# Attention block: query chunks outermost, scores in four pieces of 32 stationary columns

## The diff under test

The loop goes over chunks of 512 queries and, inside a chunk, over the 16 heads: 64 units, one score tile and about one maximum tile per slot, and the values of four tiles together as a batch, at least six slots later. Each maximum tile and each score tile is now four matmuls of 32 stationary columns, which write 32 partitions each of the same bank; maxima use 72 rows, scores 75, values 128 as before, so all three use the same tiling of 128 x 32. VectorE reduces two full maximum tiles in one instruction. A unit's keys and queries are loaded by two DMAs, its maxima are turned by VectorE and put in place by four small DMAs. The head sums are normalised without turning them (`spread_sums`, a matmul that copies each head's sum to its eight rows) and moved by DMA; the output stages of the first three chunks stand at fixed slots inside the loop.

```diff
+    UNITS = [(c, h) for c in range(NC) for h in range(H)]
+    SIZE = [BC * (c + 1) for c, h in UNITS]
+    BATCH = BC
+    S_RING, T_RING, Q_RING, P_RING, M_RING = 4, 3, 8, 16, 4
+    LEAD = (16, 20, 24, 28)
+    LAG = 6
+    COL = 32
...
+            for u in range(Q_RING):
+                load_unit(u)
+            sp.dma_start(wout_sb[:], woutT).then_inc(tail_loaded, 16)
+            sp.dma_start(bias_sb[:], ffn_bias.rearrange("(o e) -> o e", o=1).broadcast_to([BT, E])).then_inc(tail_loaded, 16)
+            sp.dma_start(x_sb[:], x.rearrange("(b p) e -> p b e", p=BT)).then_inc(tail_loaded, 16)
...
-                pe.matmul(bank[:, 0:w], q_aug[0:PAD, b, i * BT:(i + 1) * BT],
-                          k_aug[0:PAD, b, c * CW:c * CW + w], start=True, stop=True).then_inc(s_ready[b], 1)
...
-                pe.matmul(t_bank[(b * NT + u) % T_RING][:, o:CW], k_aug[:, b, j * BT:(j + 1) * BT],
-                          q_aug[:, b, c * CW + o:(c + 1) * CW], start=True, stop=True).then_inc(t_ready[b], 1)
...
+            def max_tile(i):
+                u = UNIT_OF[i]
+                c, h = UNITS[u]
+                k = i - F[u]
+                if k == 0:
+                    pe.wait_ge(unit_loaded[u % Q_RING], UNIT_LOAD * (u // Q_RING + 1))
+                if i >= S_RING:
+                    pe.wait_ge(s_reduced, REDUCED[i - S_RING])
+                cc, r = k // BC, k % BC
+                w = CW if cc < c else (r + 1) * BT
+                keys = k_aug[0:ROWS, h, cc * CW:cc * CW + w]
+                for m in range(0, BT, COL):
+                    mm = pe.matmul(s_bank[i % S_RING][m:m + COL, 0:w], q_aug[0:ROWS, u % Q_RING, r * BT + m:r * BT + m + COL],
+                                   keys, start=True, stop=True)
+                mm.then_inc(s_ready, 1)
+
+            def score_tile(g):
...
+                if j == 0:
+                    pe.wait_ge(max_loaded[u % Q_RING], MAX_LOAD * (u // Q_RING + 1))
+                o = max(j - BC * c, 0) * BT
+                bank = claim(BANK_T[g])
+                for m in range(0, BT, COL):
+                    mm = pe.matmul(bank[m:m + COL, o:CW], k_aug[0:MAXED, h, j * BT + m:j * BT + m + COL],
+                                   q_aug[0:MAXED, u % Q_RING, o:CW], start=True, stop=True)
+                mm.then_inc(t_ready, 1)
+
+            def value_batch(n):
...
+                pe.wait_ge(t_exped, (n + 1) * BATCH)
+                if last:
+                    pe.wait_ge(masked, u + 1)
+                for g in range(n * BATCH, (n + 1) * BATCH):
+                    j = g - F[u]
+                    for q in range(max(j - BC * c, 0), BC):
+                        p = g % P_RING * CW + q * BT
+                        mm = pe.matmul(o_bank[q * VW:(q + 1) * VW, 0:BT], v_head[:, v_slot(h), j, :], probs[:, p:p + BT],
+                                       start=j == 0 and h % 3 == 0,
+                                       stop=j == BC * c + q and (h % 3 == 2 or h == H - 1))
+                mm.then_inc(p_used, 1)
...
+            def claim(n):
+
+                if n >= T_RING:
+                    kind, i = BANKS[n - T_RING]
+                    taken = {"t": t_exped, "q": rest_ready, "k": rest_ready, "v": values_copied, "spread": inverted,
+                             "attend": z_ready, "y": y_copied, "f": ffn_rounded}[kind]
+                    pe.wait_ge(taken, i + 1)
+                return t_bank[n % T_RING]
...
+            pe.wait_ge(preset, 6)
             pe.wait_ge(tail_loaded, 64)
+            for g in SLOTS:
+                if 0 <= g < NT:
+                    score_tile(g)
...
+                for i in range(S_UP_TO[g - 1], S_UP_TO[g]):
+                    max_tile(i)
+                if g in PV_AT:
+                    value_batch(PV_AT[g])
...
+            def reduce_pair(i):
+                u = UNIT_OF[i]
+                k = i - F[u]
+                cc, r, b = k // BC, k % BC, i % S_RING
+                scores = s_all[:, b * CW:(b + 2) * CW].rearrange("p (a t) -> p a t", a=2)
+                dve.wait_ge(s_ready, i + 2)
+                dve.tensor_reduce(tile_max[:, u % M_RING, r:r + 2, cc], scores, AX.X, ALU.max).then_inc(s_reduced, 1)
```

More of the change, by code:

```diff
@@ L34, in postln_block_kernel @@
     ROWS = PARTS * PARTS * D
-    PAD = 96
-    AUG = 128
-    BELOW = ROWS // 32 * 32
+    MAXED = ROWS + PARTS
     VW = 32
-    HW = D + 1
+    SUM = 3 * D
     SCALE = 1.0 / 8.0
     EPS = 1e-5
+    ONES = 1.0019378662109375
+    COL = 32
     assert L == 64 and ROWS == 72
[L45 to L82, removed]
+    UNITS = [(c, h) for c in range(NC) for h in range(H)]
+    NU = len(UNITS)
+    SIZE = [BC * (c + 1) for c, h in UNITS]
+    F = [sum(SIZE[:u]) for u in range(NU + 1)]
@@ new lines, in postln_block_kernel @@
+    NT = F[NU]
+    UNIT_OF = [u for u in range(NU) for _ in range(SIZE[u])]
+    BATCH = BC
+    TRIPLETS = [(c, t) for c in range(NC) for t in range(6)]
+    LAST_UNIT = [c * H + min(3 * t + 2, H - 1) for c, t in TRIPLETS]
+    S_RING, T_RING, Q_RING, P_RING, M_RING = 4, 3, 8, 16, 4
+    LEAD = (16, 20, 24, 28)
+    LAG = 6
+    START = -4
+    S_UP_TO = {START - 1: 0}
+    for g in range(START, 0):
+        S_UP_TO[g] = F[g - START + 1]
+    for g in range(NT):
+        S_UP_TO[g] = min(NT, max(S_UP_TO[g - 1], (g + 1 + LEAD[UNITS[UNIT_OF[g]][0]]) // 2 * 2))
@@ new lines, in postln_block_kernel @@
+    ENDING = 40
+    for g in range(NT, NT + ENDING):
+        S_UP_TO[g] = NT
+    SLOTS = range(START, NT + ENDING)
+    S_LAST_AT = [min(g for g in SLOTS if S_UP_TO[g] >= F[u + 1]) for u in range(NU)]
+    TURN_AFTER = [min(NT, F[u + 1] + 4) - 1 for u in range(NU)]
+    REDUCED = []
+    for u, (c, h) in enumerate(UNITS):
+        for k in range(SIZE[u]):
+            REDUCED.append((REDUCED[F[u] - 1] if u else 0) + (k // 2 + 1 if k < BC * c else 2 * c + k - BC * c + 1))
+    PV_AT = {BATCH * n + BATCH - 1 + LAG: n for n in range(NT // BATCH)}
@@ new lines, in postln_block_kernel @@
+    ATTEND_AT = {SUMS_AT[6 * c + 5] + 14: c for c in range(NC - 1)}
+    N1 = ATTEND_AT and max(ATTEND_AT) + 6
+    TURN_Y_AT = {N1 + 16 + 4 * c: c for c in range(NC - 1)}
+    LINEAR_AT = {N1 + 22 + 4 * c: c for c in range(NC - 1)}
+    N2 = N1 + 44
+    BANKS = [("q", 0), ("k", 1), ("v", 0)]
+    BANK_T, BANK_PROJECT, BANK_V, BANK_SPREAD, BANK_ATTEND, BANK_Y, BANK_F = {}, {0: 0, 1: 1}, {0: 2}, {}, {}, {}, {}
+    for g in SLOTS:
+        if 0 <= g < NT:
+            BANK_T[g] = len(BANKS)
+            BANKS.append(("t", g))
+        if g in PROJECT_AT:
+            BANK_PROJECT[PROJECT_AT[g]] = len(BANKS)
+            BANKS.append(("q", PROJECT_AT[g]))
+        if g in VALUES_AT:
+            BANK_V[VALUES_AT[g]] = len(BANKS)
+            BANKS.append(("v", VALUES_AT[g]))
+        if g in SPREAD_AT:
+            BANK_SPREAD[SPREAD_AT[g]] = len(BANKS)
+            BANKS.append(("spread", SPREAD_AT[g]))
+        if g in ATTEND_AT:
+            BANK_ATTEND[ATTEND_AT[g]] = len(BANKS)
+            BANKS.append(("attend", ATTEND_AT[g]))
+        if g in TURN_Y_AT:
+            BANK_Y[TURN_Y_AT[g]] = len(BANKS)
+            BANKS.append(("y", TURN_Y_AT[g]))
+        if g in LINEAR_AT:
+            BANK_F[LINEAR_AT[g]] = len(BANKS)
+            BANKS.append(("f", LINEAR_AT[g]))
@@ L84, in postln_block_kernel, with v_slot, v_before @@
+    for kind, table in (("attend", BANK_ATTEND), ("y", BANK_Y), ("f", BANK_F)):
+        table[NC - 1] = len(BANKS)
+        BANKS.append((kind, NC - 1))
+    def v_slot(h):
+        return 3 if h == H - 1 else h % 3
+    def v_before(u):
+        before = [w for w in range(u) if v_slot(UNITS[w][1]) == v_slot(UNITS[u][1])]
+        return before[-1] if before else None
     with ExitStack() as ctx:
@@ L132, in postln_block_kernel @@
         y_b = sb("y_b", [BT, NB, E], bf16)
-        y_t = sb("y_t", [E, NC, CW], bf16)
+        y_t = sb("y_t", [E, 2, CW], bf16)
         f_h = sb("f_h", [BT, NB, E], f16)
@@ L260, in store_parts @@
+            for c in range(1, NC):
+                sp.dma_start(xT_sb[:, tiles_of(c)], xT[:, tiles_of(c)]).then_inc(xT_loaded[c], 16)
             def store_parts(n):
                 c, is_k = n // 2, n % 2
-                cs = slice(c * CW, (c + 1) * CW)
-                dst, src, done = (k_dram, k_parts, k_stored) if is_k else (q_dram, q_parts, q_stored)
                 sp.wait_ge(third_part, n + 1)
[L265 to L275, removed]
@@ new lines, in load_max, with move_heads @@
+            def load_max(u):
+                s, m = u % Q_RING, u % M_RING
+                sp.wait_ge(max_turned, u + 1)
+                if u >= Q_RING:
+                    sp.wait_ge(t_ready, F[u - Q_RING + 1])
+                to = q_aug[ROWS:MAXED, s, :].rearrange("p (r g a) -> p r g a", r=BC, a=VW)
+                for g in range(4):
+                    sp.dma_start(to[:, :, g, :], max_rows[g * VW:g * VW + PARTS * BC, m, :]).then_inc(max_loaded[s], 16)
+            def move_heads(n):
+                c, t = TRIPLETS[n]
```

(192 more changed lines are left out.)

825 lines of the change are left out of this document (284 added, 541 removed).

## The program it belongs to

```python
Q = (hidden_states @ Wq.T).reshape(b, t, h, d)
latent_k = hidden_states @ Wk_down.T
latent_v = hidden_states @ Wv_down.T
q_lat = jnp.einsum('bthd,hdl->bthl', Q, q_to_latent)
logits = jnp.einsum('bthl,bsl->bhts', q_lat, latent_k) / math.sqrt(l)
logits = jnp.where(causal[None, None], logits, jnp.float32(-1e+30))
attn = jax.nn.softmax(logits, axis=-1)
ctx_lat = jnp.einsum('bhts,bsl->bhtl', attn, latent_v)
heads = jnp.einsum('bhtl,hld->bthd', ctx_lat, v_up)
out = heads.reshape(b, t, h * d) @ Wout.T
# the block
x = _layernorm(x + attention(x))
x = _layernorm(x + ffn(x))     # fp8 rounding, matmul with weight.T, + bias
```

## Where the time went without the edit

| | |
|---|---|
| median of three runs | 513.78 us (513.67 to 514.24) |
| span of the profiled execution | 513.5 us |
| TensorE busy | 478.3 us (93%), 3488 matmuls |
| VectorE busy | 400.3 us (78%) |
| ScalarE busy | 340.0 us (66%) |
| GpSimd busy | 113.2 us (22%) |
| mean granted TensorE clock | 0.951 of full speed |
| chain that ended last | TensorE 87%: values 30%, scores 28%, maxima 23% of the span |

### Profiler output for the unedited kernel

One profiled execution on the slowest core, in us unless ns is written; L12 is line 12 of the kernel. 1 busy time (PEld: TensorE's weight loads), 2 busy tenths in 40 slices (PEclk: granted clock), 3 DMA queues, 4 the chain that ended last, 5 costly groups with the idle time before them and its releaser, 6 DMA issues.

```text
span 513.5 us, 10370 instructions
## 1 busy us (share of the span) xinstructions
PE 478.3 (93%) x3488; PEld 188.2 (37%) x3488; DVE 400.3 (78%) x1060; ACT 340.0 (66%) x737; POOL 113.2 (22%) x374
## 2 busy tenths in 40 slices
PE   5589999999999999999999999999999999988950
PEld 2343334343424342433333343434343424335630
DVE  4789888888888888888888788888888888833466
ACT  3500676767667667676776677677667766777796
POOL 8020121211212121212121222212131212131141
PEclk9775799999999999999999999999999999999975
DMA  4543010101010101010010101010101010000003
GB/s 125 177 136 97 1 47 3 47 2 47 2 46 1 46 1 44 3 32 15 7 40 6 40 1 46 1 46 1 46 2 46 2 48 2 1 2 1 3 1 82
DMA packets 10810, 16.63 MB, mean 32 GB/s; under 512 B 1729, under 2 KB 7809, under 8 KB 10785
## 3 DMA queue, kind: packets, MB, share of 16 engines
q1 hardware_dynamic: 10417, 15.08, 9.5%
q0 software_dynamic: 368, 1.25, 1.0%
HBM read 11.93 MB, written 4.19 MB: 31 GB/s over the span
## 4 chain that ended last, share of the span: by engine, by line
PE 87%; DVE 4%; ACT 4%; DMA 2%; issue 1%; SPq 1%; ACTq 0%; DVEq 0%
PE o_bank L674 30%; PE t_bank L648 28%; PE s_bank L636 23%; DVE tile_max L879 2%; PE s_bank L759 1%; ACT y L552 1%; PE t_bank L612 1%; ACT probs L477 1%; PE misc L683 1%; DVE masked_scores L876 1%; PE o_bank L759 1%; DVE rest L854 1%; DMA xT_sb<-in_xT 1%; ACT z L552 1%; PE misc L690 1%
## 5 line engine op out<-in xcount | busy, mean ns | idle before, releaser
L477 ACT ACTIVATE probs<-t_bank 128x512 f32<-128x512 f32 (+3 forms) x640 | 299.5, 536 | 126.5 <-PE t_bank L648 123.2
L879 DVE TENSOR_REDUCE tile_max<-s_bank 128x1 f32<-128x512 f32 x384 | 251.3, 686 | 36.0 <-PE s_bank L636 33.5
L636 PE MATMUL s_bank<-k_aug,q_aug 96*128 96x512 bf16 (+3 forms) x640 | 226.5, 363 | 8.8 <-DMA q_aug<-q_parts_dram 6.5
L648 PE MATMUL t_bank<-q_aug,k_aug 128*128 128x512 bf16 (+3 forms) x640 | 215.9, 353 | 3.9 <-ACT probs L477 3.5
L674 PE MATMUL o_bank<-probs,v_head 128*32 128x128 f32 (+3 forms) x1740 | 163.4, 425 | 0.0
L876 DVE CUSTOM_DVE_ANT_0 masked_scores<-s_bank,mask 128x128 f32<-128x128 f32 (+3 forms) x256 | 122.1, 486 | 34.9 <-PE s_bank L636 34.9
L395 POOL TENSOR_SCALAR_AFFINE_SELECT probs<-probs 128x128 f32<-128x128 f32 x256 | 73.4, 294 | 304.7 <-ACT probs L477 302.1
L648 PEld LDWEIGHTS t_bank<-q_aug,k_aug 128*128 128x128 bf16 x640 | 60.6, 98 | 160.3 <-ACT probs L477 90.7
L636 PEld LDWEIGHTS s_bank<-k_aug,q_aug 96*128 96x128 bf16 x640 | 63.3, 99 | 71.9 <-DVE tile_max L876 17.1
L674 PEld LDWEIGHTS o_bank<-probs,v_head 128*32 128x32 f32 x1740 | 44.7, 108 | 52.4 <-ACT probs L477 27.3
L876 DVE DVE_READ_ACCUMULATOR2_ANT tile_max<- 128x1 f32 x256 | 21.5, 84 | 0.0
(11 more groups left out here) (120 smaller groups left out, 177.3 us busy)
## 6 DMA issues: line engine op xcount, KB each, us to landing
k_aug<-k_parts_dram SPq DMA_DIRECT2D x15, 288.0 KB
q_aug<-q_parts_dram SPq DMA_DIRECT2D x45, 96.0 KB
q_parts_dram<-q_parts SPq DMA_DIRECT2D x4, 384.0 KB, 2.9
k_parts_dram<-k_parts SPq DMA_DIRECT2D x4, 384.0 KB, 3.2
xT_sb<-in_xT SPq DMA_DIRECT2D x4, 256.0 KB, 4.8
x_sb<-in_x POOLq DMA_DIRECT2D x1, 1024.0 KB, 8.5
out<-z SPq DMA_DIRECT2D x4, 256.0 KB, 2.5
k_aug<-k_parts_dram SPq DMA_DIRECT2D x4, 72.0 KB
```

The lines of the kernel that those rows point to most:

```text
L477: act.activation(probs[:, (b * NG + n) % P_RING, col + o:col + CW], t_bank[(b * NT + u) % T_RING][:, o:CW], ACT.Exp).then_inc(t_exped[b], 1)
L636: pe.matmul(bank[:, 0:w], q_aug[0:PAD, b, i * BT:(i + 1) * BT], k_aug[0:PAD, b, c * CW:c * CW + w], start=True, stop=True).then_inc(s_read ...
L648: pe.matmul(t_bank[(b * NT + u) % T_RING][:, o:CW], k_aug[:, b, j * BT:(j + 1) * BT], q_aug[:, b, c * CW + o:(c + 1) * CW], start=True, st ...
L879: ins = dve.tensor_reduce(top, scores, AX.X, ALU.max)
```

## Expected

The prediction took TensorE to bound the kernel: 16 heads at 24.3 us are 389 us, plus some 60 us for start and tail gives 449, taken as 444 us for a little overlap; range 420 to 474 us.

## Timing with the edit

Change in run time: +24.1%.

The changed kernel takes 638.73 us (median of four runs, 635.03 to 640.53) against 513.76 us: 1.241 times the time before, with a 95% interval of 1.236 to 1.245, that is 125 us more. Its profiled execution spans 635.6 us.

The account below looks back on a forecast made before the run.

Parts of the forecast that it names:

- the forecast's rates: TensorE in the loop: a full score follows the one before by 0.22 us; values take 0.24 us a round.
- the sum itself: Whole kernel: 389 us for 16 heads plus some 60 us outside gives 449, taken as 444 for a little overlap.
- four pieces of 32 columns stream as fast as one of 128: Score matmuls: each piece streams the whole row, so splitting saves no streaming and the four pieces must overlap.
- the gap round the values: Around each value group on TensorE: the gap goes with one tiling; 40 value rounds per head cost about 9.5 us.
- The strongest way to a slower kernel: Score matmuls: four bf16 pieces overlap only by half, a score costs 0.44 us, kernel about 680 us; slower: chance 0.07.
- VectorE was priced too low: VectorE over the whole kernel: pairing reductions shortens it to about 360 us in all, below TensorE.
- The start: Before the loop: first scores at about 33 us against 21.75, waiting for x behind eight unit loads, without a separate first pass.
- the pace of the heads: Loop over heads: 24.3 us per head, 389 us for 16, against 434 before.
- the end: After the loop: a serial tail of about 25 us.

## Looking back

### Why the prediction was wrong

The kernel was forecast at 444 us, faster by 70, and takes 639 us, slower by 125.

**The main cause is the sync engine's queue.** The change makes 64 units of 16 heads, and each unit needs its own DMAs: two loads and four to put the maxima in place, and each group of three heads four more to move its sums, 480 in all or 7.5 a unit. Each holds the queue for 0.70 to 0.82 us while it is issued, whether it carries 0.8 KB (maxima), 12 KB (sums) or 72 KB (loads). That is 5.6 to 5.9 us a unit in the first chunk, while TensorE needs far less for the units of the first two chunks: by the forecast's rates (0.22 us a full score, 0.24 us a round of values) 2.1 us for one of the first and 4.8 us for one of the second. So the first two chunks, 109 us by these rates, took 209. With one DMA in place of four for the maxima (same bytes and places, the maxima of the first 32 queries of a block copied to all four groups), the kernel took 560.2 us; with the sums moved by one DMA as well, 550.1 us. So 88.6 of the 125 us went with the number of DMAs on one queue. The kernel before issues five per head of 27 us. No run gave part of the issues to another engine.

**The step that failed** is the sum itself: it priced TensorE, VectorE, the start and the end, and had no term for the issuing of DMAs. It saw the DMAs in the diff (it counts the unit loads ahead of x) but gave them no time on their queue. The price could have been read ahead: in the kernel before, one DMA for the maxima holds the queue for 0.81 us and three loads hold it for 2.53 us. At 0.8 us, 480 of them are some 380 us of one serial queue (an estimate), and 6 us a unit, more than TensorE's 2.1 and 4.8 us.

**The clock fell with it.** In the changed kernel the granted clock is 0.50 from 100 to 140 us and 0.73 on average from 100 to 200 us, after waits of TensorE for the maxima of up to 4.5 us; two score tiles then took 0.85 us in place of 0.44. That is the lower of the two levels, 1.2 GHz. With the two single DMAs the clock is 1.00 in the middle of the second, third and fourth chunks, so there the loss went with the queue's; at the border into the second chunk it stays, at 0.72.

**That four pieces of 32 columns stream as fast as one of 128, and remove the gap round the values, was right.** In the changed kernel, at the full clock, two score tiles of four pieces each take 0.44 us and values follow directly. In the kernel before, with the pieces as the only change, a head took 24.4 to 25.4 us (forecast 24.3) in place of 26.9 to 27.7, except for three heads of 29 to 30 us where the loop returns, and the kernel 495.9 us in place of 514.4. The Trainium skill, "TensorEngine Tiling (Array Packing)", section "Tiling Modes", says that changing the tiling mode drains the engine; the trace agrees, with about 2.4 us per head that went with the change of tiling. In the changed kernel the gain is hidden: with its pieces turned back into whole matmuls it took 642.9 us, 4.2 us more, where its own runs spread over 5.5 us, and its first two chunks, where the queue binds, kept their length to 1.4 us.

**The strongest way to a slower kernel was the wrong one.** It was named as pieces that overlap only by half, at 680 us. The time came near that, but the pieces overlap in full.

**VectorE was priced too low, without effect.** It was forecast at 360 us and was busy for 413.9 us, against 400.3 before; at 65% of the span it was not the limit.

**The start and the chunk borders were too cheap by about 63 us, the pace of the heads by 35.** These keep the kernel with the two single DMAs (550 us) above the 449 us to which the forecast's terms add up. By the marks of its units: it enters its first unit at 49 us and the first units lose another 8 us, where about 35 us were forecast for the start (its first maximum tile starts at 37.5 us, against 33 forecast; the way of the first maxima to the queries had no price); the borders of the chunks, where the next chunk's queries, keys and values are projected and the last chunk's output is made, cost 14, 16 and 14 us over the pace of the units behind them, where nothing was forecast; 16 heads at the pace of mid-chunk (2.8 + 5.2 + 7.8 + 10.7 = 26.5 us) cost 424 us, where 389 were forecast; and the end costs 22 us, where 25 were. Together 49 + 8 + 44 + 424 + 22 = 547 us. The kernel before spent 434 us on its heads and 80 outside them (27.1 us a head, as the forecast read it), this one 424 and 123, so the borders and the start are also what keeps this kernel above it. Why the pace of mid-chunk is 26.5 us and not 24.3 shows in every third unit: it takes 12.0 us in the fourth chunk, while its neighbours take 10.1 us, which the forecast's rates give (10.2). In the slow unit the sums of three heads are spread and inverted, and score tiles wait for the bank in between, 17.7 us in 20 waits over the whole kernel; no run took these waits away.

**What stays open** is what makes the borders slow. At the three borders the trace shows waits of TensorE of 3.5, 6.2 and 5.7 us, for projections and inverses that VectorE reads in order behind its maxima, for maxima and for ScalarE; that is under half of what the borders cost. At the first border the clock takes part: TensorE was busy for 21.3 of 24.7 us at a granted clock of 0.72, which costs some 7 of its 14 us (an estimate: 0.28 of 24.7 us). A longer lead of the maxima did not help (555.4 us against 547.5), but that run had a lower clock as well (0.910 on average against 0.948). Letting the loop start without x gave 2.6 us, though it brought the first unit forward by 19: the first maxima waited behind sixteen loads and x, and the border into the third chunk took 36.6 us at a granted clock of 0.77 in place of 31.9 at 0.95.

### What to carry to other kernels

Count the DMAs that a change puts on one issuing queue and multiply by what one issue takes in the trace at hand, as for any engine: at 0.7 to 0.8 us each, the seven and a half per unit here are 5.6 us, however few bytes they move. Cutting work into smaller units multiplies what each unit pays once, its DMAs, its handovers and its borders; price these per unit ahead of what the inner loop gains. A queue that is empty in the profile before says nothing of the profile after, when the change is what fills it.

### What the runs showed of the hardware

A DMA of 0.8 KB took as long to issue as one of 72 KB (0.70 us against 0.71 to 0.82 us), and it landed 1.70 us after its issue began. One of 3.0 KB landed after 1.88 and 2.22 us, but after 5.46 us right behind a 1 MB load on the same queue (seen once). The Trainium skill, "DMA: Bandwidth & Descriptors", section "Issuing engines are not separate DMA queues", calls the time that the sequencer takes to start a DMA "usually small relative to the DMA itself". That does not hold here: one issue is two fifths of the 1.70 us from its start to landing, four of them follow one another for 3.0 us, and taking away 192 issues was worth 78 us.

Making each score matmul of a loop body four cost time where the loop goes back to its start: about 4.5 us for each of three returns, in the kernel before with the pieces alone. The trace shows TensorE idle there for 2.2 to 2.6 us without a wait that the profile names, and then a lower clock: 0.79 granted over the 8 us round the first return, where the kernel before has 1.00. The page's instruction queue moved 65 packets in place of 13, so the loading of instructions may be the cause; no run tested it.
